# Eight masked tiles in flight in the second layer of a graph network, without zero products for the sums

### What does this kernel compute?

```python
def _L1_gnn_ref(inputs, adj, H_v):
    scores = jnp.squeeze(inputs @ H_v, -1)
    mask = adj != 0.0
    logits = jnp.where(mask, adj * scores[None, :], neg)
    m = jnp.max(logits, axis=1, keepdims=True)
    e = jnp.where(mask, jnp.exp(logits - m), 0.0)
    s = jnp.sum(e, axis=1, keepdims=True)
    weights = e / jnp.where(s > 0, s, 1.0)
    return weights @ inputs
...
x = _layernorm(x + _L1_gnn_ref(x, adj, L1_gnn_H_v), axis=-1)
```

### Which lines change?

The second layer holds eight masked tiles (`ES = RING`) in a part of `big` that is free by then. The first product of each bank in a block opens its sums with `start`, and the zero products and their tile are gone; TensorE's wait for the averages of the block but one before stands ahead of the block. An exponential of one column ahead of the wait for `x1_ready`, and a square root of one column after the last mask's input, load ScalarE's tables. In the last block the mean of each half follows its four averages directly.

```diff
-ES = 4
+ES = RING
...
-        e_all = big[:, 3 * N:4 * N].rearrange("p (s n) -> p s n", s=4)
+        e_all = big[:, 2 * N:4 * N].rearrange("p (s n) -> p s n", s=ES)
...
-            pe.wait_ge(zeroed, 5)
-
-            def zero_sums(s):
-
-                for b in range(BS):
-                    nc.tensor.matmul(ps[:, s * BS + b, 0:2 * XW], ident_sb[:, :], zero_cols[:, :], start=True, stop=False)
-
-            zero_sums(0)
...
             with pe.Fori(0, NB // 2) as pair:
                 for s in range(2):
                     ib = pair * 2 + s
-                    def step1(k, jt, q, stop):
+                    pe.wait_ge(l1_out, 1 + ib * TB)
+
+                    def step1(k, jt, q, start, stop):
                         pe.wait_ge(e_ready, RING + k + 1)
                         for t in range(TB):
                             last = nc.tensor.matmul(sums1(s, t), e_all[:, q % ES, t * P:(t + 1) * P],
-                                                    fifth[:, bass.ds(jt * XW, F + 1)], start=False, stop=stop and t % 2 == 1)
+                                                    fifth[:, bass.ds(jt * XW, F + 1)], start=start and t % 2 == 0, stop=stop, skip_group_check=True)
                         last.then_inc(l1_mm, 1)
...
-                    pe.wait_ge(l1_out, 1 + TB + ib * TB)
-                    zero_sums(1 - s)
...
+            nc.scalar.activation(spare[:, :], eps_col[:, :], ACT.Exp)
             act.wait_ge(x1_ready, 1)
...
-            with act.Fori(0, NT // RING) as jj:
+            exps(0, 0)
+            with act.Fori(1, NT // RING) as jj:
                 exps(0, jj)
...
+            act.wait_ge(e_raw, NB * NT)
+            nc.scalar.activation(spare[:, :], eps_col[:, :], ACT.Sqrt)
             for c in range(NC - BC, NC):
                 squares(2, c)
...
-            def averages(ib):
+            def averages(ib, last=False):
...
                 for t in range(TB):
                     nc.vector.scalar_tensor_tensor(out=y_all[:, bass.ds(ib * IB + t * F, F)], in0=sums1(s, t)[:, 0:F], scalar=z1_fix[:, t:t + 1],
                                                    in1=fifth[:, bass.ds(ib * (TB * XW) + t * XW, F)], op0=ALU.mult, op1=ALU.add).then_inc(l1_out, 1)
+                    if last and t % TC == TC - 1:
+                        dve.wait_ge(l1_out, 1 + TB + ib * TB + t + 1)
+                        mean(2, ib * BC + t // TC)
...
-            averages(NB - 1)
-            dve.wait_ge(l1_out, 1 + TB + NB * TB)
-            for c in range(NC - BC, NC):
-                mean(2, c)
+            averages(NB - 1, True)
```

More of the change, by code:

```diff
@@ L147, in gnn_kernel @@
         z1_all = sb("z1_all", [P, NT])
-        zero_cols = sb("zero_cols", [P, 2 * XW])
+        spare = sb("spare", [P, 1])
         out_of_range = sb("out_of_range", [P, 2, 2])
@@ L417, in _ @@
             nc.gpsimd.memset(hx_tile[:, D:DV], 1.0).then_inc(zeroed, 1)
-            nc.gpsimd.memset(zero_cols[:, :], 0.0).then_inc(zeroed, 1)
             nc.gpsimd.memset(ones[:, :], 1.0).then_inc(zeroed, 1)
@@ L514, in _ @@
             nc.tensor.matmul(ps[0:H, 7, 0:P], d_max[:, :], ident_sb[:, :], start=True, stop=True).then_inc(d_rows_mm, 1)
-            pe.wait_ge(zeroed, 6)
+            pe.wait_ge(zeroed, 5)
             pe.wait_ge(d_diag_ready, 1)
@@ L657, in step1 @@
                             last = nc.tensor.matmul(sums1(s, t), e_all[:, q % ES, t * P:(t + 1) * P],
-                                                    fifth[:, bass.ds(jt * XW, F + 1)], start=False, stop=stop and t % 2 == 1)
+                                                    fifth[:, bass.ds(jt * XW, F + 1)], start=start and t % 2 == 0, stop=stop, skip_group_check=True)
                         last.then_inc(l1_mm, 1)
                     for q in range(ES):
-                        step1(ib * NT + q, q, q, False)
+                        step1(ib * NT + q, q, q, q == 0, False)
                     with pe.Fori(1, NT // ES - 1) as jj:
                         for q in range(ES):
-                            step1(ib * NT + jj * ES + q, jj * ES + q, q, False)
+                            step1(ib * NT + jj * ES + q, jj * ES + q, q, False, False)
                     for q in range(ES):
-                        step1(ib * NT + NT - ES + q, NT - ES + q, q, q == ES - 1)
-                    pe.wait_ge(l1_out, 1 + TB + ib * TB)
-                    zero_sums(1 - s)
+                        step1(ib * NT + NT - ES + q, NT - ES + q, q, False, q == ES - 1)
             pe.wait_ge(bad_ready[1], 1)
```

### What did one profiled run look like?

The page is one execution under the profiler, slowest core; times in us unless marked ns, Lnnn a source line. Parts: engine busy times, 40 slices in busy tenths (PEclk is TensorE's granted clock), DMA queues, the critical chain, the costliest instruction groups (busy, mean ns, idle before and its releaser), DMA issues.

```text
span 1719.8 us, 38042 instructions
## 1 busy us (share of the span) xinstructions
PE 1424.4 (83%) x13254; PEld 622.1 (36%) x13318; DVE 1551.4 (90%) x1570; ACT 1495.3 (87%) x1543; POOL 915.3 (53%) x674
## 2 busy tenths in 40 slices
PE   5888888888888888888888888888888875989987
PEld 3222222222222222222222222222222255989986
DVE  4999999999999999999999999999999976667665
ACT  2999999999999999999999999999999965766764
POOL 3666666666666667666666676666666721000000
PEclk8899999999999999999999999999999997999998
DMA  5011111111111211111112111111211115867764
GB/s 165 29 58 53 57 49 49 49 50 51 50 49 50 73 49 49 50 51 50 50 59 77 58 50 51 51 49 49 74 49 49 50 28 197 298 239 247 267 234 132
DMA packets 50131, 147.77 MB, mean 86 GB/s; under 512 B 6600, under 2 KB 15304, under 8 KB 50024
## 3 DMA queue, kind: packets, MB, share of 16 engines
q1 hardware_dynamic: 50008, 146.84, 25.4%
q10 hardware_dynamic: 64, 0.13, 0.1%
HBM read 144.26 MB, written 2.69 MB: 85 GB/s over the span
## 4 chain that ended last, share of the span: by engine, by line
DVE 39%; PE 33%; issue 22%; DVEq 2%; ACT 2%; DMA 1%; ACTq 0%; SPq 0%; POOL 0%
DVE big L975 35%; PE ps L657 12%; PE ps L529 10%; PE ps L536 5%; PE ps L550 5%; DVEq L973 2%; ACT big L833 1%; DVE big L1226 1%; PE ps L596 1%; DVE fifth L1177 1%; ACT big L847 1%; DVE big L1246 1%; DMA agg<-adjT 0%; DVEq L975 0%; PE ps L501 0%
## 5 line engine op out<-in xcount | busy, mean ns | idle before, releaser
L975 DVE SCALAR_TENSOR_TENSOR big<-ps,low_d,fifth 128x1024 f32<-128x1024 f32 x1024 | 1232.4, 1276 | 33.5 <-PE ps L536 31.8
L715 ACT ACTIVATE big<-big,w_exp 128x1024 f32<-128x1024 f32 x1024 | 1152.0, 1144 | 80.8 <-DVE big L975 55.9
L550 PE MATMUL ps<-big,h_tile 128*32 128x256 f32 x8192 | 629.9, 391 | 0.0
L536 PE MATMUL ps<-q_rows,pick_sb 24*128 24x512 bf16 x2048 | 399.6, 387 | 169.9 <-DVE big L975 169.9
L424 POOL TENSOR_TENSOR fifth<-fifth,adj_in 128x1024 f32<-128x1024 f32 x130 | 331.2, 2567 | 379.1 <-DVE fifth L889 379.1
L536 PEld LDWEIGHTS ps<-q_rows,pick_sb 24*128 24x128 bf16 x2048 | 96.2, 91 | 645.3 <-DVE big L975 562.2
L550 PEld LDWEIGHTS ps<-big,h_tile 128*32 128x32 f32 x8192 | 175.6, 108 | 226.7 <-issue 190.9
L657 PE MATMUL ps<-fifth,big 128*128 (+1 forms) x2048 | 241.3, 282 | 18.9 <-DVE big L1226 18.9
L431 POOL TENSOR_TENSOR rest<-rest 128x1024 bf16<-128x1024 f32 x130 | 246.9, 1899 | 10.2
L657 PEld LDWEIGHTS ps<-fifth,big 128*128 128x128 f32 x2048 | 239.9, 199 | 20.3 <-issue 15.6
L429 POOL TENSOR_TENSOR rest<-adj_in 128x1024 f32<-128x1024 f32 x130 | 246.0, 1892 | 0.0
(11 more groups left out here) (130 smaller groups left out, 315.7 us busy)
## 6 DMA issues: line engine op xcount, KB each, us to landing
adj_in<-adjT SPq DMA_DIRECT2D x128, 512.0 KB, 3.6
agg<-adjT SPq DMA_DIRECT2D x128, 512.0 KB, 4.6
z_wide<-z_inv_rows SPq DMA_DIRECT2D x32, 128.0 KB, 4.3
big<-xT SPq DMA_DIRECT2D x4, 512.0 KB, 5.4
adj_in<-x SPq DMA_DIRECT2D x4, 512.0 KB, 4.2
out<-big SPq DMA_DIRECT2D x8, 256.0 KB, 4.5
big<-pick SPq DMA_DIRECT2D x1, 512.0 KB, 6.9
q_rows<-part_dram SPq DMA_DIRECT2D x2, 192.0 KB
```

Source lines behind the costliest of these rows:

```text
L536: last = nc.tensor.matmul(z_ps[:, q, b, :], pick_sb[b * HP:b * HP + QT, h, :], q_rows[b * HP:b * HP + QT, ib * IB + b * HALF:ib * IB + (b ...
L550: last = nc.tensor.matmul(acc[c * HP:(c + 1) * HP, g, b, half * QUART:(half + 1) * QUART], h_tile[:, q, g * HG + c, :], weights[:, q, g * ...
L715: nc.scalar.activation(weights[:, q, h, :], weights[:, q, h, :], ACT.Exp, scale=w_exp[:, h:h + 1]).then_inc(weight_ready, 1)
L975: nc.vector.scalar_tensor_tensor(out=weights[:, q, h, :], in0=z_ps[:, q, :, :].rearrange("p b n -> p (b n)"), scalar=low_d[:, bass.ds((jt ...
```

### What were the times without the change?

| what | value |
|---|---|
| time, median of 3 runs (lowest to highest) | 1719.55 us (1717.41 to 1721.67) |
| the profiled execution: time, span | 1721.6 us, 1719.8 us |
| TensorE busy, share of the span | 1424.4 us, 83% |
| VectorE busy | 1551.4 us, 90% |
| ScalarE busy | 1495.3 us, 87% |
| GpSimd busy | 915.3 us, 53% |
| second layer's matmuls (L657) busy | 241.3 us in 2048 instructions |
| second layer's exponentials (L847) busy | 156.2 us in 128 |
| second layer's masks (L1226) busy | 153.9 us in 128 |

### What was predicted before the run?

The prediction took TensorE to bound the second layer; 18 us there after the clock's share, 2 us at the end and nothing or a little at the start were put at about 19.5 us, giving 1700 us, range 1694 to 1708 us.

### Faster or slower?

Faster: a run takes 1.7% less time than it did.

The changed kernel takes 1688.50 us (median of 4 runs, 1688.25 to 1689.23) against 1718.62 us for the kernel before in the same comparison (1717.41 to 1721.67): a ratio of 0.9825 with a 95% interval of 0.9812 to 0.9839, 30.1 us less. The forecast was 1700 us, with a range from 1694 us. The profiled execution of before (1721.6 us) is one of its longer ones, so the two traces differ by more than the medians: spans of 1719.8 and 1686.7 us, 33.1 us.

A forecast was written before the change was run, and what follows sets the result against it.

The forecast's parts named there:

- the clock term: Second layer: without pauses the granted clock would be about 0.945 throughout, 242.5 us for the tiles, so 18 us of gain remain.
- TensorE bounds the second layer: Second layer, first block: TensorE never pauses at 1.887 us a tile; ScalarE and VectorE need about 1.24 us each.
- eight in flight remove both pauses of each block change: Block changes of the second layer: about 15 us of TensorE work outlasts the waits, removing pauses of 14.5 us in all.
- The zero products, three times 1.78 us, leave the path: Between the blocks of the second layer: the zero products, three times 1.78 us, should go.
- 128 tiles take 241.5 us: Second layer without pauses or zero products: 128 tiles at 1.887 us are 241.5 us, 19.2 us less.
- Four tiles took 7.16 us after a pause: Second layer: 1.79 us a tile after a pause, taken as sign of a higher clock in stretches that hold pauses.
- At the end about 2 us: Kernel end: first mean 1.1 us sooner, a 1.28 us table load gone, some lost to VectorE's order; 2 us.
- At the start nothing or a little: Start of the second layer: the table load is hidden, but the first tile's transfer lands at nearly the same time.
- The way to a slower kernel that the forecast named: Whole second layer: continuous matmuls push the clock to about 0.86, tiles need 266 us, kernel 1723 us; slower given 0.02.

### Why was the prediction wrong: the clock term had the wrong sign?

The forecast was 1700 us; 1688.5 us were measured. The main cause of the measured 30.1 us (1718.6 to 1688.5 us) is that with eight masked tiles in flight TensorE no longer stands still between the blocks. That gains twice: the pauses themselves, 14.5 us of the trace before, and the time that the matmuls lost behind them at a granted clock of 0.50, most of the 9.9 us by which the same 2048 matmul instructions became shorter (241.3 to 231.4 us). The three stretches of 16 tiles that began behind the long pauses took 31.70, 30.50 and 31.70 us before, where 16 tiles at 1.00 take 28.6 us: 8.1 us more in all. The kernel before with eight in flight and nothing else of the change took 23.3 us less than before (1696.5 against 1719.8 us), with products of 231.3 us; the changed kernel with four in flight took 20.2 us more than with eight (1708.7 against 1688.5 us), and its pauses and 5.4 us of matmul time were back.

Point by point:

- *TensorE bounds the second layer, and eight in flight remove both pauses of each block change.* Right: the idle time between the blocks is gone, and all 2048 matmul instructions stand in one piece of 231.4 us.
- *The zero products, three times 1.78 us, leave the path.* Right in the trace: with eight in flight and nothing else of the change they still stood between the blocks, 1.78 us each, and with the whole change nothing stands there. No run took them out alone.
- *32 tiles of the first block take 60.40 us, so 128 tiles take 241.5 us; and the clock takes some of the gain back, since uninterrupted matmuls run at 0.95 and 0.91: 242.5 us at about 0.945.* This step failed. The layer took 231.4 us, 11.1 us less than forecast: where the clock was to cost 1 us, the products came out 10.1 us below the 241.5 us. Without pauses the clock was 1.00 from about 6 us behind the start to the end of the layer. The forecast had taken the mean of a stretch for a steady pace. The 60.40 us of the first block hold some 6 us at 0.50 at its start; a block that TensorE reaches without a pause takes 57.2 us, so the sum charged 3.2 us too much to each of three blocks. The stretch of 31.7 us with 0.91 began right behind a pause of 3.46 us: some 6 us at 0.50, and then 1.00 (1.00 in a window from 1552 to 1572 us).
- *Four tiles took 7.16 us after a pause, so the clock is higher behind a pause.* The row was read wrongly. No pause stands ahead of these four tiles: they follow the first block and the zero products directly, TensorE had been at work since 1444.6 us, and the window from 1500 to 1520 us, which holds them, has 1.00. So this row speaks for a full clock in uninterrupted matmuls, and against the forecast. So the clock fell because TensorE had paused, and the stretch that held the pauses had a mean of 0.99 because the slow start behind its second pause came in the next window. The Trainium skill, "TensorE: Matmul & The Clock Gate", section "HAM oscillation — how this bites in real kernels", tells the same of a kernel whose waits between bursts of matmuls throttle the array, so that the next burst starts at half rate. The trace agrees, with 0.50 from 1540.4 to 1546 us behind the pause of 3.46 us.
- *That the clock follows the pause* was tried by itself. A bare pause of about 5.7 us behind each block of the changed kernel made it 1713.1 us, with 0.50 behind the pauses and products of 238.4 us. The same hold, filled with products that are thrown away, made it 1705.7 us, with 1.00 behind each hold and products of 230.9 us. Both held the blocks back for nearly the same time (5.7 and 6.0 us a block); TensorE idle or at work made the difference.
- *At the end about 2 us.* Measured 2.6 us: 11.9 in place of 14.5 us behind the last product. *At the start nothing or a little.* Measured 1.2 us: the first product starts at 1443.39 in place of 1444.63 us, since a table load of 1.28 us no longer stands ahead of the first exponential. These two terms together were undersized by 1.8 us. And the forecast's own terms, 18.2 us in the layer and 2 us at the end, make 20.2 us, not the 19.5 us that it used.

The sum of the two traces: 1.2 us at the start, 14.5 us of pauses, 5.3 us of zero products, 9.9 us of matmul time, 2.6 us at the end. That is 33.5 us for spans that differ by 33.1 us; the records of neighbouring instructions overlap a little. The medians differ by 30.1 us, since the profiled execution of before was one of its longer ones (1721.6 us, with a median of 1718.6 us). The way to a slower kernel that the forecast named, a clock of 0.86 from uninterrupted matmuls, did not come about: uninterrupted matmuls had 1.00.

### What carries over to other kernels?

A granted clock of 0.91 over a stretch was here a mean of two levels: cut such a stretch into windows of 2 us and see where the low part lies, and what TensorE did just before it, ahead of using the mean as a pace. For the same reason a time per tile that is taken from a block with a slow start must not be multiplied by all blocks. Where a pause of TensorE was followed by a stretch at 0.50, it cost its own length and about half of that stretch, here about 3.5 us and 1.9 to 3.1 us more; deeper buffers that remove the pause gain both. And an equal total can hide two different causes: with the pause filled by 25 narrow products a block the kernel took 1712.8 us, as with the bare pause (1713.1 us), since TensorE stood for 3.92 us at another place; with 7 wide products it took 1705.7 us.

### What did the runs show of the hardware that was not expected?

- A pause of nearly the same length is not always followed by a fall: with four in flight in the changed kernel the clock stood at 0.50 behind pauses of 3.45 and 3.43 us, and at 1.00 behind another one of 3.43 us. Why, no run here shows. The short pauses of the kernel before (1.28 us at the first block change) were not followed by one (1.00 from 1522.4 to 1529.8 us).
- With 50 more matmul instructions behind each block TensorE stood for 3.92 us at the one place where its outer loop goes back; with 14 in their place it did not stand. The rows of its waits name no engine. But the DMA queue for instructions (q8) moved 16 packets of 16 KB within the layer in that run, against 6 in the changed kernel and 6 with the 14 instructions. In these two runs none falls into the second pass of the outer loop; with the 50 nine do, the first of them within the stand. That points to code that is loaded anew; that TensorE waited for it is not shown.
- The ring's transfers moved 412 to 422 GB/s in the first 12 us of the layer, at a DMA share of 1.02 to 1.05, where ScalarE and VectorE had eight buffers to fill. With four buffers, in the kernel before, the rate was 406 GB/s until 1447 us and 299 GB/s in the next 4 us. In the two middle blocks, which TensorE paces, it was 294 GB/s.
